# Four-layer sandwich on eight cores: feed-forward weights and the first half's normalisation prepared inside the attention section, residuals as one instruction a tile

## The chip, the cores and the metric

One Trainium2 chip, all eight cores, one program. Each core takes one of two batch rows whole (1024 tokens of 128 numbers) through the first attention and the first feed-forward part, and 256 tokens of it (its own) through the last layer. The metric is device microseconds of the slowest core, from one run to the next; a profiled execution gives, beside its own time, the span of each core from its first to its last instruction. A core has TensorE (PE), VectorE (DVE), ScalarE (ACT), GpSimd (POOL) and SyncE (SP, which issues the transfers); each works through its own instructions in order and waits on counters.

## The reference

```
x = data                                       # 2 x 1024 x 128
x = x + LN(attention0(LN(x)))                  # 16 heads of 64, softmax(q k^T / 8) v, then W_out
x = x + LN(ffn0(LN(x)))                        # sigmoid encoder 128->256, s2c 256->64, router with tanh,
                                               # best 2 of 8 experts (64->128 relu ->64), c2s 64->256 sigmoid,
                                               # decoder 256->128 sigmoid, LayerNorm with ln_g, ln_b
x = x + LN(attention1(LN(x)))                  # linear: (q k^T) v without softmax, 8 heads of 16
x = x + LN(ffn1(LN(x)))                        # best 2 of 8 experts, 128->512 gelu ->128
```

LN is a LayerNorm without weights: mean and variance of a token's 128 numbers. It does not see a constant added to all 128 numbers of a token.

## The kernel before

The program is two sections with a barrier of all engines between them (line 150 stands for its instructions): `attention` (L138) and `behind_attention` (L1146).

**Attention.** Pairs of heads, 8 of them, and two halves of 512 query tokens give 16 half steps (`HALVES`). A half step has four periods (`UNIT_PERIODS`), each with two key tiles: scores on TensorE, exponentials on ScalarE into a ring of eight probability tiles (`exponential`, L624), weighing on TensorE (`weigh`, L392). Beside them `places` (L85) lists by hand what else each period does: maxima for the next half step, projections, the products of sums. ScalarE writes a ring slot again only when TensorE has weighed it and its keys are summed. The key sums (L992) are GpSimd's, seven additions of 128x1024 a half step; in the last half step GpSimd adds head 0 and VectorE (`add_last_keys`, L873) head 1. From these sums TensorE makes the token sums (`sum_tokens`, L418), VectorE inverts them, and the last two half steps' outputs are added to `m.y` by `add_tokens` (L833), scaled by the inverses. The weights of the layers behind are loaded by SyncE in six portions in the middle of the attention (`load_ffn_weights`, L1114). At the attention's end ScalarE loads the table of the square root (L720).

**Behind the attention.** The 1024 tokens are two halves, p = 0 and 1, of four tiles of 128. At the section's start TensorE turns the linear attention's weights (`prepare_weights`, L1293) and runs filler products (`keep_warm`, L77); GpSimd clears and fills small tiles (L1248 to L1266) and subtracts the leading parts of the encoder's, router's and experts' weights (L1272), which ScalarE has copied as `w_hi` (L1627 to L1630); VectorE takes statistics of `m.y` for both halves, applies them to two tiles of each (ScalarE to the other two), adds the result to `m.x`, takes statistics of `m.x` and applies these likewise into `xn`. `Norms` (L996) holds the steps: `stats` (four L1008, four L1011, then a counter), `root` on ScalarE (L1019), `inverse` (L1026), `factors` (also the shift, L1031), `apply` (L1038) and `apply_scalar` (L1047). `Chain.link` makes VectorE wait for its own last instruction. Then, for both halves: `turn_x` (four transposes, L1290), the copy `xT_hi` on ScalarE and the rest `xT_lo` on VectorE (L1728), `encode` (six products, L1310 to L1312, sigmoids L1577), `condense` (two products with `s2c`, L1320; then ScalarE L1582, VectorE L1733), `route` (L1326), `gate`, and the experts. Behind the second feed-forward part's layer norm the same four steps add and normalise again (`again_apply`, `add_ffn`, `x_stats`, `x_apply`). GpSimd splits the last layer's weights into a leading part and a rest, eight tiles of 128x512 (L1275, L1277), each after its own load, which SyncE issues at the section's start (L1238). The last layer chooses experts with `pick_two` (L1052); ScalarE gives it a tanh after the seventh of its gelus (L1689).

The order of VectorE in the period loop of the attention is `first`, inversion, `second`, `early` and `late`, and then `add_last_keys` (L904 to L920). TensorE's order at the section's start:

```
prepare_weights()
keep_warm(nc, m, C[0], 9)
pe.wait_ge(s["root"][0], 2)
keep_warm(nc, m, C[0], 7)
for p in R2:
    turn_x(p)
for stage in (encode, condense):
    for p in R2:
        stage(p)
```

## Time and profile before

| | |
|---|---|
| median of 3 runs | 514.29 us (513.12 to 514.53) |
| the profiled execution | 513.11 us |
| its spans | 507.5 to 511.3 us; core 5 is the slowest, and its trace is read |
| busy, core 5 | TensorE 465.1 us, GpSimd 316.3, VectorE 282.7, ScalarE 264.5 |
| granted TensorE clock, mean | 0.969 in core 5, 0.967 to 0.977 in all |
| attention section | up to 386.8 us |
| section behind it | from 386.8 us to the end |

A row of the timeline has the start in us from the span's start, the time it takes, engine, line, operation, output<-inputs with partitions x elements and type, and a count where like instructions are merged; in brackets stands how long the engine sat idle before it and what released it. Rows of the chain that ended last carry start, time and what it was. The granted clock is a share of full speed: 1 is 2.4 GHz, 0.5 is 1.2 GHz.

### The profile page before, as it was taken

To read this page: it belongs to the slowest core of one execution; us is meant where nothing else is said; L and a number is where in the kernel's file an instruction comes from. 1 tells how busy PE (TensorE), PEld (TensorE's weight loads), DVE (VectorE), ACT (ScalarE), POOL (GpSimd) and SP (SyncE) were. 2 spreads that over 40 slices of the span, in tenths; PEclk is the share of its full clock that TensorE was granted. 3 is DMA by queue.
4 is the path that set the end of the run, shared out by engine and by line. 5 is a ranking of instruction groups with operands and counts; after the bars stand their busy time and mean duration, and the time that the engine had idled before them with its cause. 6 is when DMAs were issued, how large, how long until landed. Compare 5 with 4: busy or idle time off the path is not lost. (4 is left out here: it accounts for less than half of the span.)

```text
span 511.3 us, 7259 instructions; the slowest of 8 cores (507.5 to 511.3 us)
## 1 busy us (share of the span) xinstructions
PE 465.1 (91%) x2679; PEld 245.1 (48%) x2679; DVE 282.7 (55%) x520; ACT 264.5 (52%) x407; POOL 316.3 (62%) x183
## 2 busy tenths in 40 slices
PE   6899999989999998999999899999995699948995
PEld 2554444545444554444444454444552454515695
DVE  6465455646555464565546465465458545593523
ACT  3865455545554564465464555454435565342554
POOL 3538786868777986888888689788944922000000
PEclk9799999999999999999999999999995889988999
DMA  3200000201010010114101001000006600000000
GB/s 100 44 12 1 1 22 11 58 1 32 21 22 23 11 30 0 32 38 43 29 6 33 3 20 34 1 21 7 16 0 168 161 1 1 2 0 1 0 3 10
DMA packets 31575, 13.06 MB, mean 26 GB/s; under 512 B 17450, under 2 KB 28468, under 8 KB 31540
## 3 DMA queue, kind: packets, MB, share of 16 engines
q1 hardware_dynamic: 31540, 12.60, 10.3%
q8 instruction: 21, 0.34, 0.3%
q14 instruction: 14, 0.11, 0.1%
HBM read 12.34 MB, written 0.19 MB: 25 GB/s over the span
## 5 line engine op out<-in xcount | busy, mean ns | idle before, releaser
L992 POOL TENSOR_TENSOR key_sum<-key_sum,probs 128x1024 f32<-128x1024 f32 (+1 forms) x96 | 222.4, 2317 | 52.0 <-ACT probs L633 44.2
L777 DVE TENSOR_REDUCE maxima<-mx 128x2 f32<-128x1024 f32 x120 | 146.7, 1222 | 98.3 <-PE mx L337 98.2
L633 ACT ACTIVATE probs<-scores 128x1024 f32<-128x1024 f32 x128 | 124.3, 1023 | 63.3 <-PE scores L382 51.1
L403 PE MATMUL pv<-probs,v 128*64 128x512 f32 x512 | 123.8, 605 | 0.0
L337 PE MATMUL mx<-ka,q_hi 64*128 64x512 f32 x248 | 63.6, 509 | 12.1 <-DVE maxima L777 11.0
L403 PEld LDWEIGHTS pv<-probs,v 128*64 128x64 f32 x512 | 31.1, 136 | 55.1 <-issue 48.6
L382 PE MATMUL scores<-q_hi,kd_hi 64*128 64x512 f32 x256 | 54.1, 418 | 0.0
L382 PE MATMUL scores<-q_hi,kd_lo 64*128 64x512 f32 x256 | 50.7, 390 | 0.0
L382 PE MATMUL scores<-q_lo,kd_hi 64*128 64x512 f32 x256 | 50.5, 389 | 0.0
L337 PEld LDWEIGHTS mx<-ka,q_hi 64*128 64x128 f32 x248 | 23.5, 185 | 53.2 <-DVE maxima L777 34.2
L992 POOL TENSOR_TENSOR key_sum<-probs 128x1024 f32<-128x1024 f32 (+1 forms) x16 | 37.3, 2333 | 9.1 <-ACT probs L633 9.1
L81 PE MATMUL C_half<-ident_bf 128*128 128x512 bf16 x63 | 19.0, 441 | 9.4 <-ACT rstd_half L1019 9.2
L382 PEld LDWEIGHTS scores<-q_hi,kd_lo 64*128 64x128 f32 x256 | 24.2, 184 | 5.6
L639 ACT COPY raw<-pv 128x512 f32<-128x512 f32 x16 | 9.4, 587 | 33.6 <-PE pv L403 33.6
L382 PEld LDWEIGHTS scores<-q_lo,kd_hi 64*128 64x128 f32 x256 | 24.2, 185 | 5.2
L382 PEld LDWEIGHTS scores<-q_hi,kd_hi 64*128 64x128 f32 x256 | 24.4, 187 | 4.6 <-issue 2.4
L976 POOL TENSOR_TENSOR heads_out<-raw,inv_sum 128x512 f32<-128x512 f32 x14 | 17.9, 1279 | 12.1 <-DMA inv_sum<-inv_sums 11.9
L785 DVE SCALAR_TENSOR_TENSOR q_lo<-misc,b_qk,q_hi 128x512 fp32r<-128x512 f32 x14 | 10.5, 750 | 20.9 <-ACT q_hi L594 20.9
L653 ACT CAST shift<-misc 128x512 bf16<-128x512 f32 x16 | 9.4, 587 | 21.7 <-PE misc L356 21.7
L589 ACT ACTIVATE ka<-misc,b_qk 128x512 fp32r<-128x512 f32 x14 | 9.7, 692 | 14.7 <-PE misc L311 14.7
L316 PE MATMUL misc<-xT_hi,w_hi 128*128 128x512 f32 x32 | 16.3, 509 | 1.0 <-DVE w_lo L731 0.7
L438 PE MATMUL misc<-w_out,heads_out 128*128 128x128 f32 x112 | 16.2, 288 | 0.0
(338 smaller groups left out, 653.4 us busy)
## 6 DMA issues: line engine op xcount, KB each, us to landing
inv_sum<-inv_sums SPq DMA_DIRECT2D x28, 128.0 KB, 2.9
w_raw<-in_L_ffn_W_dram SPq DMA_DIRECT2D x8, 256.0 KB, 5.7
w<-in_L_ffn_W_dram SPq DMA_DIRECT2D x8, 256.0 KB, 6.9
w_raw<-in_L_attn_W_qkv_dram SPq DMA_DIRECT2D x8, 128.0 KB, 2.4
sum_cols<-row_sum SPq DMA_DIRECT2D x56, 1.0 KB, 1.7
x<-in_L_attn_data_dram SPq DMA_DIRECT2D x4, 128.0 KB, 3.5
probs<-in_L_attn_W_qkv_dram SPq DMA_DIRECT2D x2, 256.0 KB, 5.1
w_out<-in_L_attn_W_out_dram SPq DMA_DIRECT2D x1, 512.0 KB
```

The lines of the kernel that those rows point to most:

```text
L81: nc.tensor.matmul(bank[:, 0:BANK], m.ident_bf[:, :], m.ident_bf[:, :].unsqueeze(1).broadcast_to([P, TILES, P]), start=True, stop=True)
L316: nc.tensor.matmul(out[:, :], w_hi[:, j, :], xT_hi[:, cols], start=True, stop=False)
L337: last = nc.tensor.matmul(out[:, h, :], q_hi[st % 2][HALF[h], tok], ka[st % 2][HALF[h], C[kc]], start=True, stop=True)
L382: last = nc.tensor.matmul(out[:, h, :], keys[b][HALF[h], tok], queries[b][HALF[h], C[c]], start=restart and part == 0, stop=not restart an ...
L403: last = nc.tensor.matmul(pv[HALF[h], :], v[:, kt, cols], probs[:, u % RING, h, :], start=kt == 0, stop=kt == KEY_TILES - 1)
L438: last = nc.tensor.matmul(out[:, tok], heads_out[:, tok], w_out[:, half // 2, :], start=True, stop=True)
L589: return nc.scalar.activation(ka[st % 2][:, C[kc]], ps[:, :], ACT.Identity, bias=b_qk[:, st, 1:2])
L633: nc.scalar.activation(probs[:, u % RING, :, :], scores[u % 2][:, :, :], ACT.Exp, scale=HD ** -0.5).then_inc(s["exp_done"], 1)
L777: nc.vector.tensor_reduce(maxima[:, i // 2, :, i % 2], mx[:, :, :], X, ALU.max).then_inc(s["mx_free"], 1)
L785: nc.vector.scalar_tensor_tensor(out=q_lo[st % 2][:, C[c]], in0=misc[:, :], scalar=b_qk[:, st, 0:1], in1=q_hi[st % 2][:, C[c]].bitcast(F32 ...
L976: nc.gpsimd.tensor_tensor(heads_out[:, :], raw[:, :], inv_sum[:, :], ALU.mult).then_inc(s["normalised"], 1)
L992: nc.gpsimd.tensor_tensor(key_sum[half % 2][:, heads, :], old, probs[:, u % RING, heads, :], ALU.add).then_inc(s["keys_added"], 1)
```

## The change

- In the attention's last pair of heads ScalarE copies the leading parts of the weights behind two periods (n = 57 and 58), VectorE subtracts them and makes the small constants in periods 60 and 61 (`prepare_small`, `prepare_experts`), and TensorE turns the linear attention's weights in period 62 (`turn_weights`), with ScalarE copying them.
- GpSimd's clears and `select` move to just before its first key sum. It no longer sums keys in the last half step: VectorE adds both heads.
- VectorE takes the statistics of the first half of `m.y` in period 62, and behind the last key sum adds that half to `m.x`, takes its statistics and applies them to all four tiles, before the last half step's output is added to `m.y`. ScalarE's two roots for it stand around its copy of the last output, and the table load of L720 is gone as an instruction of its own.
- Behind the barrier the first half is turned, encoded and condensed first; the second half's normalisation goes on beside it, and its turning follows six filler products. The sixteen filler products at the start are gone.
- A residual is x + y * (1 / deviation), one instruction a tile (`add_residual`); the subtraction of the mean, a constant of the token, is left out, collected for the own tiles in `own_shift`, and added before the last sums. It replaces shift, application and sum at three places.
- GpSimd splits the last layer's weights from the section's start on.

The moved allocations of tiles and the lists of counters are left out here.

```diff
         if not nxt:
             second = [("token_proj", 2 * st)]
+            early = [("turn_weights", 0)]
...
-                pe.wait_ge(s["keys_added"], (half + 1) * 7)
                 if half == HALVES - 1:
                     pe.wait_ge(s["last_keys"], 7)
+                else:
+                    pe.wait_ge(s["keys_added"], (half + 1) * 7)
...
+                elif what == "turn_weights":
+                    pe.wait_ge(s["wo_ordered"], 1)
+                    out, f = take(name), m.ffn
+                    for c in range(3):
+                        nc.tensor.transpose(out[:, c * P:(c + 1) * P], f.qkv_raw[:, c, :], m.ident[:, :])
+                    nc.tensor.transpose(out[:, 3 * P:4 * P], f.wo_ordered[:, :], m.ident[:, :]
+                                        ).then_inc(s["misc_full"], 1)
...
+                elif what == "turn_weights":
+                    ps = got(name)
+                    nc.scalar.copy(f.qkv_T[:, :, :], ps[:, 0:3 * P].rearrange("p (c d) -> p c d", c=3))
+                    nc.scalar.copy(f.wo_T[:, :], ps[:, 3 * P:4 * P]).then_inc(s["misc_free"], 1)
...
+                if n == LAST * PERIODS + 1:
+                    act.wait_ge(s["ffn_loaded"], 16 * FFN_LOADS)
+                    nc.scalar.copy(f.e1_hi[:, :, :], f.e1_raw[:, :, :])
+                elif n == LAST * PERIODS + 2:
+                    nc.scalar.copy(f.enc_hi[:, :], f.enc_raw[:, :])
+                    nc.scalar.copy(f.r1_hi[:, :], f.r1_raw[:, :])
+                    nc.scalar.copy(f.dec_bias[:, :], f.dec_b[0:M0, :]).then_inc(s["w_hi"], 1)
+            first_half = Norms(nc, act, s, 0, m.eps)
+            first_half.root(m.n[0], TILES)
             fetch_out(HALVES - 1)
+            first_half.root(m.n[0], TILES)
...
-            nc.scalar.activation(sum_cols[:, 0:1], m.eps[:, 0:1], ACT.Sqrt)
...
                 wait(dve, s["last_keys"], kt - 1)
-                total = key_sum[(HALVES - 1) % 2][:, 1, :]
-                old = probs[:, (u - 1) % RING, 1, :] if kt == 1 else total
-                nc.vector.tensor_tensor(total, old, probs[:, u % RING, 1, :], ALU.add).then_inc(s["last_keys"], 1)
+                total = key_sum[(HALVES - 1) % 2][:, :, :]
+                old = probs[:, (u - 1) % RING, :, :] if kt == 1 else total
+                nc.vector.tensor_tensor(total, old, probs[:, u % RING, :, :], ALU.add).then_inc(s["last_keys"], 1)
...
+            def prepare_small():
+                dve.wait_ge(s["w_hi"], 1)
+                nc.vector.tensor_tensor(f.enc_lo[:, :], f.enc_raw[:, :], f.enc_hi[:, :].bitcast(F32), ALU.subtract)
+                nc.vector.tensor_tensor(f.r1_lo[0:M0, :], f.r1_raw[0:M0, :], f.r1_hi[0:M0, :].bitcast(F32), ALU.subtract)
+                nc.vector.tensor_tensor(f.dec_bias[REST_ROW, :], f.dec_b[REST_ROW, :],
+                                        f.dec_bias[REST_ROW, :].bitcast(F32), ALU.subtract)
+                nc.vector.tensor_copy(f.wo_ordered[:, :].rearrange("p (d h) -> p d h", h=HEADS1),
+                                      f.wo[:, :].rearrange("p (h d) -> p d h", h=HEADS1)).then_inc(s["wo_ordered"], 1)
+                for e in range(EXPERTS):
+                    nc.vector.memset(f.rank[:, e:e + 1], float(EXPERTS - e))
+                nc.vector.tensor_reduce(f.same_head[:, :], m.ident[:, :].rearrange("p (d h) -> p h d", h=HEADS1), X,
+                                        ALU.add)
+            def prepare_experts():
+                nc.vector.tensor_tensor(f.e1_lo[0:M0, :, :], f.e1_raw[0:M0, :, :], f.e1_hi[0:M0, :, :].bitcast(F32),
+                                        ALU.subtract)
...
                 for name in early + late:
                     fetch(name)
+                if n == (HALVES - 1) * UNIT_PERIODS:
+                    prepare_small()
+                elif n == (HALVES - 1) * UNIT_PERIODS + 1:
+                    prepare_experts()
+                elif n == (HALVES - 1) * UNIT_PERIODS + 2:
+                    dve.wait_ge(s["mx_free"], in_mx[("token_proj", NORMAL)] + 1)
+                    first_half.stats(m.n[0], [m.y[:, t, :] for t in range(TILES)])
                 if n >= (HALVES - 1) * UNIT_PERIODS:
                     for kt in (2 * n % KEY_TILES, 2 * n % KEY_TILES + 1):
                         if kt > 0:
                             add_last_keys(kt)
+            x = [m.x[:, t, :] for t in range(TILES)]
+            first_half.inverse(m.n[0], TILES)
+            add_residual(nc, m, ch, 0, [m.y[:, t, :] for t in range(TILES)], 0)
+            first_half.stats(m.n[0], x)
             invert_tokens(HALVES - 1)
+            first_half.inverse(m.n[0], TILES)
+            first_half.apply(m.n[0], x, [m.xn[0][:, t, 0:P] for t in range(TILES)], range(TILES)
+                             ).then_inc(s["xn_vector"], 1)
             add_tokens(("token_proj", HALVES - 1))
         @block.gpsimd
...
+            f = m.ffn
+            nc.gpsimd.memset(f.e1_lo[:, :, :].bitcast(F32), 0.0)
+            nc.gpsimd.memset(f.r1_lo[:, :].bitcast(F32), 0.0)
+            for p in range(2):
+                nc.gpsimd.memset(m.xn[p][:, :, P:P + 2], 1.0)
+            made = inv_sum[0:EXPERTS, :].rearrange("e (k two m) -> e k two m", two=2, m=M0)
+            nc.gpsimd.memset(made, 0.0).then_inc(s["select"], 1)
...
+            nc.gpsimd.tensor_copy(f.select[:, :, :, :], made).then_inc(s["select"], 1)
+            nc.gpsimd.memset(f.two_rows[:, :].bitcast(F32), 0.0).then_inc(s["two_rows"], 1)
+            pool.wait_ge(s["two_rows"], 1)
+            for row in (LEAD_ROW, REST_ROW):
+                nc.gpsimd.memset(f.two_rows[row, :].bitcast(F32), 1.0).then_inc(s["two_rows"], 1)
+            pool.wait_ge(s["two_rows"], 3)
+            pool.wait_ge(s["select"], 3)
...
                     pool.wait_ge(s["misc_full"], in_misc[("proj", half - 1)] + 1)
                 nc.gpsimd.tensor_tensor(heads_out[:, :], raw[:, :], inv_sum[:, :], ALU.mult).then_inc(s["normalised"], 1)
-            for half in range(HALVES):
-                heads = slice(0, 1 if half == HALVES - 1 else 2)
...
-            nc.gpsimd.memset(e1_lo[:, :, :].bitcast(F32), 0.0)
-            nc.gpsimd.memset(r1_lo[:, :].bitcast(F32), 0.0).then_inc(s["split"], 1)
-            pool.wait_ge(s["split"], 1)
-            pool.wait_ge(s["w_hi"], 1)
-            for lo, raw, hi in ((enc_lo[:, :], w.enc_raw[:, :], enc_hi[:, :]),
-                                (r1_lo[0:M0, :], w.r1_raw[0:M0, :], r1_hi[0:M0, :]),
-                                (e1_lo[0:M0, :, :], w.e1_raw[0:M0, :, :], e1_hi[0:M0, :, :])):
-                nc.gpsimd.tensor_tensor(lo, raw, hi.bitcast(F32), ALU.subtract).then_inc(s["split"], 1)
+            pool.wait_ge(s["xn_vector"], 1)
...
-            def prepare_weights():
-                pe.wait_ge(s["ffn_loaded"], 16 * FFN_LOADS)
-                for c in range(3):
-                    nc.tensor.transpose(D[1][:, c * P:(c + 1) * P], w.qkv_raw[:, c, :], m.ident[:, :])
-                pe.wait_ge(s["wo_ordered"], 1)
-                nc.tensor.transpose(D[1][:, 3 * P:4 * P], wo_ordered[:, :], m.ident[:, :]).then_inc(s["weights_turned"], 1)
...
-            prepare_weights()
-            keep_warm(nc, m, C[0], 9)
-            pe.wait_ge(s["root"][0], 2)
-            keep_warm(nc, m, C[0], 7)
-            for p in R2:
-                turn_x(p)
-            for stage in (encode, condense):
-                for p in R2:
-                    stage(p)
+            turn_x(0)
+            encode(0)
+            condense(0)
+            keep_warm(nc, m, C[1], 6)
+            turn_x(1)
+            encode(1)
+            condense(1)
...
+            pe.wait_ge(s["scaled_scalar"], 1)
             keep_warm(nc, m, C[0], 8)
...
-            for p in R2:
-                norms[p].root(n[p], TILES)
-            act.wait_ge(s["weights_turned"], 1)
-            nc.scalar.copy(qkv_T[:, :, :], D[1][:, 0:3 * P].rearrange("p (c d) -> p c d", c=3))
-            nc.scalar.copy(wo_T[:, :], D[1][:, 3 * P:4 * P]).then_inc(s["weights_T"], 1)
-            for p in R2:
-                apply_half(p, list_of(half(m.y, p)), list_of(post[p])).then_inc(s["post_scalar"], 1)
...
-            for p in R2:
-                norms[p].root(n[p], TILES)
-            for p in R2:
-                apply_half(p, list_of(half(m.x, p)), list_of(xn[p])).then_inc(s["xn_scalar"], 1)
...
+            norms[1].root(n[1], TILES)
+            take_x(0)
+            norms[1].root(n[1], TILES)
+            encode(0)
+            apply_half(1, list_of(half(m.x, 1)), list_of(xn[1])).then_inc(s["xn_scalar"], 1)
+            condense(0)
+            take_x(1)
+            encode(1)
+            condense(1)
+            for p in R2:
+                route(p)
...
-            for p in R2:
-                norms[p].root(n[p], TILES)
-            for p in R2:
-                again(p)
-            for p in R2:
-                norms[p].root(n[p], TILES)
+            for _ in range(2):
+                for p in R2:
+                    norms[p].root(n[p], TILES)
...
-            nc.scalar.activation(n[1].rstd[:, 0:1], m.eps[:, 0:1], ACT.Gelu)
+            nc.scalar.activation(n[1].shift[:, 0:1], m.eps[:, 0:1], ACT.Gelu)
...
+def add_residual(nc, m, ch, p, src, which):
+    w = m.n[p]
+    if p == 0:
+        nc.vector.scalar_tensor_tensor(
+            out=m.own_shift[:, which, :], in0=w.mv[:, 0:OWN_TILES, 0], scalar=-1.0, in1=w.rstd[:, 0:OWN_TILES],
+            op0=ALU.mult, op1=ALU.mult)
+    for t in range(TILES):
+        x = m.x[:, p * TILES + t, :]
+        last = nc.vector.scalar_tensor_tensor(out=x, in0=src[t], scalar=w.rstd[:, t:t + 1], in1=x,
+                                              op0=ALU.mult, op1=ALU.add)
+    ch.link(last)
...
+            def residual(p, src, which):
+                norms[p].inverse(n[p], TILES)
+                add_residual(nc, m, ch, p, list_of(src), which)
+            norms[1].stats(n[1], list_of(half(m.y, 1)))
+            split_x(0)
+            residual(1, half(m.y, 1), 0)
+            x_stats(1)
+            x_apply(1)
+            condense(0)
+            split_x(1)
+            condense(1)
             find_gates()
             split_gates(0)
             weigh(0, 0)
...
             again_stats(0)
             finish_second()
             again_stats(1)
-            for stage in (again_apply, add_ffn, x_stats, x_apply):
+            for p in R2:
+                residual(p, post[p], 1)
+            for stage in (x_stats, x_apply):
                 for p in R2:
                     stage(p)
...
             ch.link(nc.vector.tensor_tensor(post1[:, :, :], by_tile(A[0], OWN_TILES), over_tiles(w.bo, OWN_TILES), ALU.add))
             norms[0].stats(n[0], list_of(post1, OWN_TILES))
             norms[0].factors(n[0], OWN_TILES)
-            ch.link(norms[0].apply(n[0], list_of(post1, OWN_TILES), list_of(xn1, OWN_TILES), range(OWN_TILES)))
-            ch.link(nc.vector.tensor_tensor(own, own, xn1[:, :, :], ALU.add))
+            for t in range(OWN_TILES):
+                last = nc.vector.scalar_tensor_tensor(out=own[:, t, :], in0=post1[:, t, :], scalar=n[0].rstd[:, t:t + 1],
+                                                      in1=own[:, t, :], op0=ALU.mult, op1=ALU.add)
+            ch.link(last)
+            ch.link(nc.vector.tensor_tensor(m.own_shift[:, 2, :], m.own_shift[:, 1, :], n[0].shift[:, 0:OWN_TILES], ALU.add))
             norms[0].stats(n[0], list_of(own, OWN_TILES))
             norms[0].factors(n[0], OWN_TILES)
             norms[0].apply(n[0], list_of(own, OWN_TILES), list_of(xn1, OWN_TILES), range(OWN_TILES)).then_inc(s["xn1"], 1)
...
                 nc.vector.tensor_scalar(g1.weight1[:, :], g1.gap[:, :], 0.5, 0.5, ALU.mult, ALU.add)
                 ch.link(nc.vector.tensor_scalar(g1.weight2[:, :], g1.gap[:, :], -0.5, 0.5, ALU.mult, ALU.add))
+            ch.link(nc.vector.tensor_tensor(m.own_shift[:, 2, :], m.own_shift[:, 2, :], m.own_shift[:, 0, :], ALU.add))
+            for t in range(OWN_TILES):
+                last = nc.vector.tensor_scalar(own[:, t, :], own[:, t, :], m.own_shift[:, 2, t:t + 1], None, ALU.add)
+            ch.link(last)
             pick_two(nc, ch, g1, logits1, None, rank, s["gap1"], s["tanh1"], halves_of_tanh).then_inc(s["gates1"], 1)
             dve.wait_ge(s["gates1"], 1)
             for e in range(EXPERTS):
```

## Rows read from the trace of the kernel before

**Rows 1.** The page, part 1: busy time of TensorE, its share, its instructions
```profile
PE 465.1 (91%) x2679; PEld 245.1 (48%) x2679; DVE 282.7 (55%) x520; ACT 264.5 (52%) x407; POOL 316.3 (62%) x183
```
**Rows 2.** The chain that ended last, 378 to 412: start us, us, what
```profile
395.69 1.61 DVE shift L1031
397.30 1.96 DVE xn_half L1038 x2
...
401.26 1.11 PE A_half L1290 x4
402.38 0.43 PE B_half L1310
...
404.67 0.23 PE B_half L1310
...
406.05 3.59 PE D_half L1320 x8
...
411.18 0.45 PE A_half L1326
```
**Rows 3.** Timeline, attention's end: start, us, engine, operation, count [idle before <-releaser]
```profile
373.36 2.29 DVE L828 SCALAR_TENSOR_TENSOR y<-mx,inv_tok,y 128x128 f32<-128x128 f32 x8 [1.62 <-PE mx L449]
...
377.22 3.44 POOL L992 TENSOR_TENSOR key_sum<-key_sum,probs 128x512 f32<-128x512 f32 x2 [1.66 <-ACT probs L633]
...
380.40 0.59 ACT L639 COPY raw<-pv 128x512 f32<-128x512 f32 x1 [2.35 <-PE pv L403]
...
380.72 1.95 PE L426 MATMUL misc<-ones,key_sum 128*128 128x1 f32 x16 [0.36 <-POOL key_sum L992]
...
382.59 1.16 PE L449 MATMUL mx<-w_out,raw 64*128 64x128 f32 x16
...
385.02 1.28 ACT L720 ACT_TABLE_LOAD   x1
385.11 0.69 DVE L844 TENSOR_TENSOR y<-y,heads_out 128x512 f32<-128x512 f32 x1
```
**Rows 4.** Timeline, start of the second section
```profile
386.82 0.88 DVE L1008 BATCH_NORM_STATS2 stats_half<-y 128x6 f32<-128x128 f32 x4 [1.02 <-PEq L150]
...
388.14 0.30 ACT L1019 ACTIVATE rstd_half<-mv,eps 128x4 f32<-128x4 f32 x1 [1.62 <-DVE mv L1011]
```
**Rows 5.** Timeline of GpSimd: its first key sum, its last clear
```profile
34.09 2.35 POOL L992 TENSOR_TENSOR key_sum<-probs 128x1024 f32<-128x1024 f32 x1 [3.34 <-ACT probs L633]
...
390.52 0.30 POOL L1266 MEMSET r_lo<- 128x64 f32 x1
```
**Rows 6.** Timeline, VectorE: a sum of 256 elements in the last layer
```profile
474.31 0.42 DVE L1864 TENSOR_TENSOR x<-x,decoded_half 128x256 f32<-128x256 f32 x1
```
**Rows 7.** Timeline, VectorE: four instructions of the residual's kind
```profile
449.92 1.13 DVE L1781 SCALAR_TENSOR_TENSOR post_half<-post_half,rstd_half,ln_b 128x128 f32<-128x128 f32 x4
```
**Rows 8.** Timeline, ScalarE: the encoder's first sigmoid
```profile
404.31 0.69 ACT L1577 ACTIVATE spikes_half<-B_half,enc_b 128x512 f32<-128x512 f32 x1
```
**Rows 9.** Stretches of core 6: busy of PE, PEld, DVE, ACT, POOL, PEclk, DMA share, GB/s
```profile
386.00:400.00 14.00, 9.47 (x24) 3.50 (x24) 13.41 (x51) 6.77 (x19) 10.22 (x18) 0.50 0.92 257
```
**Rows 10.** Timeline, GpSimd: first of eight pairs that split the last layer's weights
```profile
397.23 0.60 POOL L1275 CAST w_hi<-w_raw 128x512 fp32r<-128x512 f32 x1
397.91 1.26 POOL L1277 TENSOR_TENSOR w_lo<-w_raw,w_hi 128x512 fp32r<-128x512 f32 x1
```
**Rows 11.** Transfers issued from 386 to 387.2: count, KB each, median us to landing
```profile
w_raw<-in_L_ffn_W_dram SPq DMA_DIRECT2D x2, 256.0 KB, 4.5
```
**Rows 12.** Timeline, VectorE behind the first feed-forward part
```profile
454.90 0.14 DVE L1026 RECIPROCAL rstd_half<-rstd_half 128x4 f32<-128x4 f32 x1
...
458.17 0.87 DVE L1008 BATCH_NORM_STATS2 stats_half<-x 128x6 f32<-128x128 f32 x4
```
**Rows 13.** Timeline, VectorE: after the wait for ScalarE's tanh in the last choice of experts
```profile
483.81 0.17 DVE L1875 TENSOR_SCALAR g_weight<-g_gap 128x2 f32<-128x2 f32 x1 [1.61 <-ACT g_gap L1692]
```
**Rows 14.** A stretch of the profiled core, columns as in rows 9
```profile
414.00:418.00 4.00, 4.00 (x12) 3.17 (x13) 2.85 (x13) 2.36 (x4) 0.00 (x0) 0.57 0.00 0
```

155 lines of the change are left out of this document (52 added, 103 removed).

## Prediction

> **What bounds the kernel now.** I read three views in order. The page first: TensorE is busy for 91% of the span [rows 1], so inside the attention's steady steps nothing that the change moves to VectorE, ScalarE or GpSimd can shorten the run. Next the chain of work that ended last, in the stretch the change touches. From the start of the second section at 386.8 us to 401.2 us it lies on VectorE, on both halves' normalisations one after the other, and only then does it pass to TensorE, at half speed first (0.43 us a product, later 0.23), to reach the second half's router product at 411.18 us [rows 2]. That is 24.4 us from the section's start. Three pieces of the chain are swollen: a scale-and-shift on 128x4 numbers takes 1.61 us, two 128x128 applications 1.96. Last the timeline of the attention's end: GpSimd's last key sum ends at 380.66, TensorE's two groups of products follow, VectorE ends at 385.80, ScalarE at 386.52 with a table load, and the next section starts 0.25 us later [rows 3, 4].
>
> So the question is how much of the 24.4 us goes, and what the tail of the attention pays for it.
>
> **The early part.** GpSimd's clearing and selecting (small instructions from 386.8 to 390.8 us, some 4 us) moves ahead of its first key sum, where it sits idle 3.34 us already [rows 5]; the first sum starts about 0.5 us late, and the next one had another idle gap. I take nothing. If the gaps were not there, 4 us of lag would still have a ring of eight probability tiles, some 18 us of work, ahead of it. ScalarE's copies of the router's, encoder's and experts' weights (about 2 us in two steps) and the 0.75 us copy of the turned weights stand behind the exponentials of their steps, in which ScalarE waits for scores anyway; what is queued behind them is the next exponential, not yet due. Value nothing, bound 0 to +0.5 us.
>
> **The attention's last step.** TensorE gains four transposes, 0.7 us, in the step before the last; they delay its last weighing from 380.4 to about 381.1, which is hidden if the key sums end later still. They do. Both heads' sums of the last half now sit on VectorE: seven instructions of 128x1024. The trace has 0.69 us for 512 elements a partition [rows 3] and 0.42 for 256 [rows 6], which is 0.27 us for every 256 beyond 0.15, so an estimate of 1.23 us each, 8.6 in all. VectorE's queue from the 373.36 row on: token products 2.29, ends at 375.65 [rows 3]; statistics of the first half, 1.3 from the first of them to the root behind them [rows 4], ends at 377.0; four key sums, ends at 381.95. GpSimd ended the same work at 380.66, so TensorE's summing is 1.3 us late: it runs 381.95 to 383.9 (1.95), and the raw product to 385.1 (1.16) [rows 3].
> Meanwhile VectorE does what it did not do before: inverse and a small product 0.35, four residual instructions 1.13 [rows 7], statistics 1.3 (384.75), the reciprocal of the sums 0.2, the second inverse after ScalarE's 0.3 us root [rows 4] (385.3), four applications about 1.15 (386.45), then the old tail of four instructions 1.13 and one of 0.69: 388.3. The root's table load (1.28) now lies behind the last exponential, ends near 380.3, and is hidden by the wait for the last weighing; the old one after the end is gone. Its 0.7 us between VectorE's end and ScalarE's end is therefore saved, and the section starts at 388.3 + 0.25 = 388.55. Term: **+1.8 us**. Bounds: +1.1 if TensorE's groups, not VectorE, come last, +3 if the key sums run at 1.4 us each and the root is waited for.
>
> **The section's front.** I walk it from its start, t. VectorE: statistics of the second half 1.3, root 0.3 on ScalarE (t+1.7). TensorE turns the first half at once, 1.11 at half clock [rows 2]; copy 0.59 on ScalarE and subtraction 0.69 on VectorE [rows 3] give t+2.9, and the six encoder products at 0.43 end at t+5.9. VectorE: inverse, four residuals 1.13, statistics 1.3: t+5.55; root t+5.9. Behind that root, in ScalarE's order, stand the sigmoids of the half that is ready: here the change adds a wait. The load of their table, 1.28, is now bare: t+7.2, first sigmoid 0.69 [rows 8] t+7.9. TensorE condenses the first half, 3.59 for both halves at full clock [rows 2], so about 1.9 with its latency: t+9.8; then six filler products 1.3, turn 0.5, copy, subtraction, first encoder products 0.9, sigmoids 1.3, condensing 1.9, ScalarE 0.7 and VectorE 0.75: route of the second half at t+18.1.
> That is at full clock. Before the change, filler products lead TensorE up to full speed ahead of the turning; now none stand there, and the first condensing comes after waits. At half clock it takes 1.75 us more. The nearest rows go both ways: in the profiled core the spacing fell from 0.43 to 0.23 during the encoder products, and core 6 was at 0.50 through a whole 14 us of this stretch, fillers and all [rows 2, 9]. I take half clock for that one group: t+19.85. Term: 24.4 - 19.85 = **-4.55 us**, bounds -6.3 (full clock) and -2.8 (half clock also in encoding and condensing the second half).
>
> **Contention.** GpSimd's split of the last layer's weights alternates 0.60 and 1.26 us [rows 10], and the swollen VectorE rows at 395.69 and 397.30 each end where one of these, or the 2.4 us one before, ended [rows 2, 10]: such a VectorE instruction gets one turn per GpSimd instruction. After the change GpSimd starts as soon as the first weight tile has landed, 4.5 us after issue [rows 11], so at t+4.5. The four residuals run t+3.1 to t+4.25: just ahead. The scale, shift and applications at t+5.9 do meet it, up to 2.2 us more, but TensorE comes for them only at t+11. Value nothing, bound 0 to +2.7 (four instructions, one turn each; two turns take 1.92, so 3.84 less the 1.13 that they cost alone).
> The Trainium skill, SBUF — State Buffer, section Who interferes with whom, says that a VectorE instruction with two SBUF inputs contends with a GpSimd one that reads SBUF and that whoever issues first holds the shared pair for its whole length. It speaks against this change, since the residual in one instruction has two SBUF inputs and GpSimd now starts earlier; if the weights landed first the sum would be 2.7 us worse, which is the second rival below. By this rule, the trace agrees with its 1.61 us for a 128x4 instruction.
> Another page gives a price that would matter: the Trainium skill, ScalarE: Activation LUTs, section What ACT_TABLE_LOAD costs, has 2.66 us with the drain for a switch of table. By it the load behind the root would cost 1.4 more and the gain would be 2.1. The trace's 1.28 is used, with the next sigmoid directly behind it.
>
> **Residuals later on.** Behind the first feed-forward part the stretch from 454.90 to 458.17 [rows 12] (two halves: inverse, shift, applications, ScalarE's share, sum) becomes two inverses, one small product and eight instructions at 0.28: 2.85 against 3.27, **-0.4 us**. In the last layer the application 0.6 and the sum 0.42 [rows 6] become two instructions 0.57 and one of 0.2: **-0.3 us**. The correction of the own tiles, about 0.8 us ahead of the choice of experts, is covered: VectorE sits there 1.61 us for ScalarE's tanh, which ScalarE issues after its seventh gelu [rows 13]. Without that cover it costs 0.8.
>
> **Sum.** +1.8 - 4.55 - 0.4 - 0.3 = -3.45 us against the profiled execution (513.11 us, span 511.3): 509.7. That execution was 1.2 us below the median 514.29; against the median I forecast **510.8 us**. A measurement of this kernel can tell about 0.3%, 1.5 us, from no change: faster is below 512.7, slower above 515.8.
>
> **The rivals.**
> 1. Warm front: full clock from the first encoder products on, and perhaps one dip less later (TensorE ran 414 to 418 at 0.57 [rows 14], where the products stand at 0.43 for 0.23, some 1.6 us). 514.29 - 5.2 = 509.1, with the dip 507.5. For it: the profiled core rose during twelve encoder products [rows 2], and six stand here. Against: nothing leads up any more. 0.15.
> 2. Contention: the residuals meet GpSimd's split, 510.8 + 2.7 = 513.5. For it: 0.25 us of margin between t+4.25 and t+4.5. Against: four and a half microseconds to landing is measured with the same issues ahead. 0.15.
> 3. The tail eats it, or the change does not do what it says: the queue of VectorE in the last two steps ends 2 us later than worked out and the section starts near 390.5, 512.8, or the first half's early normalisation finds ScalarE still waiting for the second half's root and only the weights' preparation counts, 514. Middle 513.3. Against: the waits in the rows add up without that. 0.12.
> 4. Slower: TensorE stays at half clock from the attention's end through the second half's condensing, routing and gates, because the front has idle gaps of 2 us and no filler. Price beyond the forecast: filler 1.3, turn 0.5, encoding 0.7, condensing 1.75, and router, first experts and gates 1.7, together 6: 516.8. It decides if the granted clock has not risen when the first half is condensed. For it: core 6 [rows 9]. Against: the profiled core rose during its encoder products [rows 2]. 0.08.
>
> **How the numbers follow.** The forecast (509.4 to 512.4) has 0.50. Range 507.8 to 514.2: down to the warm case with the dip, up past rivals 2 and 3; about 0.18 stays outside, nearly all above. Faster: 0.48 of the forecast, 0.15, and 0.07 of rivals 2 and 3: 0.70. Slower 0.08. The rest, 0.22, is within 0.3%.
>
> **What would show it.** VectorE's last key sum ending near 382, its end near 388.3, the section's start near 388.5; the key sums at 1.2 us. The second half's route 20 us after the section's start. The table load bare ahead of the first sigmoid. Residual instructions at 0.28 us, not 1. A granted clock of 1 by the filler. Wrong would be: GpSimd late for an exponential in the first halves, the chain still on VectorE between the section's start and the first turning, or the last layer's choice of experts late for its turning.

## The result, and the profile after

The changed kernel runs in 512.28 us (median of 19 runs) beside 513.99 for the kernel before (20 runs): ratio 0.9974, 95% interval 0.9963 to 0.9986, a gain of 1.3 us by the ratio where 3.5 was forecast. The interval lies below 1, so it is faster; at 0.26% the gain is just under the 0.3% that the prediction took for the smallest that can be told from no change. Medians and ratios here and below leave out six executions (one of the changed kernel, the others in three of the experiments) in which the cores of one die or both showed a lower granted clock and the time was 2 to 12% longer. The profiled execution took 513.84 us; its slowest core, 4, spans 512.1.

The page of the kernel after, first line, busy times, and the granted clock in 40 slices:
```profile
span 512.1 us, 7194 instructions; the slowest of 8 cores (506.4 to 512.1 us)
...
PE 465.7 (91%) x2669; PEld 245.2 (48%) x2669; DVE 288.7 (56%) x529; ACT 260.6 (51%) x396; POOL 302.6 (59%) x173
...
PEclk9799999999999999999999999999995679979999
```
Against [rows 1] TensorE's busy time has not fallen (465.1), and the clock row has a hole of three slices (5, 6, 7, from 384 us): TensorE crosses most of the changed stretch at half clock.

The page can't say where time went, since the start of the first exponential of the half steps differs from core to core and between the two kernels by up to 2.4 us (30.3 to 32.7), for reasons that lie ahead of the change. So I cut every core's timeline at the same instructions and took means of eight cores, in us: *tail*, from VectorE's last sum into y from the projections (L822, now L845) to the section's first statistics; *front*, from there to the second half's router product (L1326, now L1396); *experts*, to the last decoded copy; *later norms*, to the last layer's first product over the normalised rows; *Gram*, from there to its first transposes; *own*, to the first product of the last experts.

| | tail | front | experts | later norms | Gram | own |
|---|---|---|---|---|---|---|
| before | 23.18 | 24.59 | 35.80 | 14.82 | 2.22 | 12.79 |
| after | 25.04 | 22.57 | 34.97 | 14.37 | 1.86 | 12.49 |
| difference | +1.86 | -2.02 | -0.83 | -0.45 | -0.36 | -0.30 |
| forecast | +1.8 | -4.55 | 0 | -0.4 | 0 | -0.3 |

Three terms of the sum came out to a tenth of a microsecond. The front missed by 2.5. Sum: -2.10. Of it, later first exponentials (31.93 against 31.17 on the mean) take 0.76 and the stretch from there to the tail, 332.0 for 331.8, takes 0.2. That leaves 1.1 us in the mean span of these two executions; 1.3 is what all runs give.

The tail, in the timeline of core 4 after (start us, us, engine, line, operation, count, idle before and its releaser), which answers to [rows 3, 4]:
```profile
364.93 0.69 DVE L845 TENSOR_TENSOR y<-misc,y 128x512 f32<-128x512 f32 x1 [3.90 <-PE misc L440]
...
374.63 2.29 DVE L851 SCALAR_TENSOR_TENSOR y<-mx,inv_tok,y 128x128 f32<-128x128 f32 x8 [0.42 <-PE mx L451]
...
378.15 5.18 DVE L905 TENSOR_TENSOR key_sum<-key_sum,probs 128x1024 f32<-128x1024 f32 x4
...
379.93 1.28 ACT L1096 ACT_TABLE_LOAD   x1
...
383.39 2.57 PE L428 MATMUL misc<-ones,key_sum 128*128 128x1 f32 x16 [1.18 <-DVE key_sum L905]
...
383.53 1.13 DVE L1141 SCALAR_TENSOR_TENSOR x<-y,rstd_half,x 128x128 f32<-128x128 f32 x4
...
385.88 2.08 PE L451 MATMUL mx<-w_out,raw 64*128 64x128 f32 x16
...
388.01 1.12 DVE L851 SCALAR_TENSOR_TENSOR y<-mx,inv_tok,y 128x128 f32<-128x128 f32 x4 [0.26 <-PE mx L451]
...
389.31 0.69 DVE L867 TENSOR_TENSOR y<-y,heads_out 128x512 f32<-128x512 f32 x1 [0.18 <-ACT heads_out L741]
```
VectorE's last key sum ends 1.2 us after TensorE could have begun, the table load is hidden, and the section begins at 390.33. The two groups on TensorE take 2.57 and 2.08, not 1.95 and 1.16: half clock, before the section has begun. That is so in three cores (3, 4 and 7), whose tails are 25.2 to 25.4; in the other five the groups take 1.95 and 1.16, and the tail is 24.9.

The front, in the chain that ended last, core 4 after (start us, us, what), which answers to [rows 2]:
```profile
390.33 0.88 DVE stats_half L1085 x4
...
393.26 2.98 DVE x L1141 x4
...
397.90 1.28 ACT L1640
...
399.20 0.70 ACT spikes_half L1640
...
399.94 3.68 PE D_half L1391 x4
403.62 2.10 PE C_half L81 x6
405.71 0.45 PE A_half L1371 x4
...
409.29 1.95 PE D_half L1391 x4
...
412.77 0.45 PE A_half L1396
```
The same four residual instructions that take 1.13 us at 383.53 take 2.98 at 393.26, and everything to the route hangs behind them. The timeline of the same core, and then that of core 1, say who was beside them:
```profile
393.26 2.97 DVE L1141 SCALAR_TENSOR_TENSOR x<-y,rstd_half,x 128x128 f32<-128x128 f32 x4
393.51 0.61 POOL L1356 CAST w_hi<-w_raw 128x512 fp32r<-128x512 f32 x1 [3.13 <-DMA w_raw<-in_L_ffn_W_dram]
...
394.20 1.27 POOL L1358 TENSOR_TENSOR w_lo<-w_raw,w_hi 128x512 fp32r<-128x512 f32 x1
```
```profile
390.29 0.61 POOL L1356 CAST w_hi<-w_raw 128x512 fp32r<-128x512 f32 x1 [2.73 <-DMA w_raw<-in_L_ffn_W_dram]
390.44 3.92 DVE L1141 SCALAR_TENSOR_TENSOR x<-y,rstd_half,x 128x128 f32<-128x128 f32 x4
```
In core 4 GpSimd starts 3.2 us behind the section's start, when the first weight tile lands, and catches the residuals on their way. In five cores (1, 2, 3, 5, 6) it starts at 2.7 to 2.9, ahead of the first residual at 2.93, and the four take 3.88 to 4.05. The mean of the eight cores is 3.53, which is 2.40 more than 1.13.

The forecast had GpSimd at 4.5, from the profiled core of the kernel before [rows 11]. The first tile's own time from issue to landing, in that core (5) and in core 1 of the same execution:
```profile
w_raw<-in_L_ffn_W_dram SPq DMA_DIRECT2D x1, 256.0 KB, 4.4
```
```profile
w_raw<-in_L_ffn_W_dram SPq DMA_DIRECT2D x1, 256.0 KB, 3.0
```
Six of its eight cores have 3.0 to 3.7 there, and two, the profiled one among them, 4.4 and 4.5. The number was right for its core, and that core was one of the two latest.

### The profile page after: what moved, and what is told of

Read it like the earlier page. It is cut to its first block and busy times, and to the rows that moved or that the text cites. A ratio compares the mean times of both kernels' runs of the same rounds, so it can differ in the third digit from the quotient of the medians.

```text
span 512.1 us, 7194 instructions; the slowest of 8 cores (506.4 to 512.1 us)
## 1 busy us (share of the span) xinstructions
PE 465.7 (91%) x2669; PEld 245.2 (48%) x2669; DVE 288.7 (56%) x529; ACT 260.6 (51%) x396; POOL 302.6 (59%) x173
## 5 line engine op out<-in xcount | busy, mean ns | idle before, releaser
L1069 POOL TENSOR_TENSOR key_sum<-key_sum,probs 128x1024 f32<-128x1024 f32 x90 | 214.1, 2379 | 42.9 <-ACT probs L642 35.6
L338 PEld LDWEIGHTS mx<-ka,q_hi 64*128 64x128 f32 x248 | 23.5, 185 | 53.9 <-DVE maxima L800 34.8
L1069 POOL TENSOR_TENSOR key_sum<-probs 128x1024 f32<-128x1024 f32 x15 | 35.6, 2376 | 3.0 <-ACT probs L642 2.8
L383 PEld LDWEIGHTS scores<-q_hi,kd_lo 64*128 64x128 f32 x256 | 24.2, 184 | 5.6
L383 PEld LDWEIGHTS scores<-q_lo,kd_hi 64*128 64x128 f32 x256 | 24.3, 185 | 5.1
L81 PE MATMUL C_half<-ident_bf 128*128 128x512 bf16 x53 | 15.8, 437 | 7.3 <-ACT rstd_half L1096 7.2
L1096 ACT ACTIVATE rstd_half<-mv,eps 128x4 f32<-128x4 f32 (+1 forms) x13 | 3.8, 296 | 26.6 <-DVE mv L1088 26.6
```

Of the source, the lines that this page charges most:

```text
L81: nc.tensor.matmul(bank[:, 0:BANK], m.ident_bf[:, :], m.ident_bf[:, :].unsqueeze(1).broadcast_to([P, TILES, P]), start=True, stop=True)
L338: last = nc.tensor.matmul(out[:, h, :], q_hi[st % 2][HALF[h], tok], ka[st % 2][HALF[h], C[kc]], start=True, stop=True)
L383: last = nc.tensor.matmul(out[:, h, :], keys[b][HALF[h], tok], queries[b][HALF[h], C[c]], start=restart and part == 0, stop=not restart an ...
L1069: nc.gpsimd.tensor_tensor(key_sum[half % 2][:, :, :], old, probs[:, u % RING, :, :], ALU.add).then_inc(s["keys_added"], 1)
```

## The experiments

All kernels ran beside the kernel before on the same chips; the intervals are of the ratio to it.

**GpSimd's split one stage later.** From the kernel after, the wait ahead of the split is for both applications, not for the first (VectorE counts the one of the attention and the one of the front):
```diff
-            pool.wait_ge(s["xn_vector"], 1)
+            pool.wait_ge(s["xn_vector"], 2)
```


> The changed kernel, but GpSimd begins to split the last layer's weights only after the second half of tokens is normalised (it waits for the second count instead of the first). My theory: the four residual instructions of the second half took 2.97 us instead of 1.13 because the first weight tile had landed 3.1 us after the section's start and each then waited for one GpSimd instruction. So here they take 1.13 us, and the stretch from the section's start to the second half's route, 22.57 us as the mean of eight cores, falls by about 1.8 to 20.8. Rival (TensorE's clock alone makes the front long, VectorE has slack): the residuals fall to 1.13 but the stretch stays within 0.4 us of 22.57. Second rival (GpSimd's splitting is late for something further on): the stretch shortens and a later one grows.

Measured: 508.85 us, ratio 0.9910 (0.9894 to 0.9926). Timeline of its core 4:
```profile
390.99 1.14 DVE L1141 SCALAR_TENSOR_TENSOR x<-y,rstd_half,x 128x128 f32<-128x128 f32 x4
...
394.10 0.60 DVE L1115 TENSOR_SCALAR xn_half<-x,mv,rstd_half 128x128 f32<-128x128 f32 x2
394.76 0.61 POOL L1356 CAST w_hi<-w_raw 128x512 fp32r<-128x512 f32 x1 [6.66 <-DVE xn_half L1115]
```
The residuals are back at 1.14, the applications at 0.60 (2.04 after), and the mean front is 19.75 us, 2.82 less, where 1.8 less was expected. The expectation took core 4's 1.84 us of waiting; the mean of eight cores is 2.40, and the first condensing, which now begins 2.40 us sooner, also takes 3.18 instead of 3.63. The applications are no rival here: in the kernel after they end at 401.3 in core 4, and TensorE turns that half only at 405.5. The prediction's number for the front was 19.85; the eight cores lie between 18.17 and 21.03. GpSimd's 3.5 us of lost time are waited for nowhere: experts 34.77 (34.97 after).

**More fillers on TensorE.** Four filler products ahead of the first half's encoding and eight ahead of its condensing:
```diff
             turn_x(0)
+            keep_warm(nc, m, C[1], 4)
             encode(0)
+            keep_warm(nc, m, C[1], 8)
             condense(0)
```


> The changed kernel with filler products on TensorE in its two idle gaps at the section's front: four between the first half's turning and its encoding, eight between encoding and condensing. My theory: the granted clock rises before the first condensing, which then takes 1.9 us instead of 3.7, and the six fillers behind it 1.3 instead of 2.1; the stretch from the section's start to the second half's route falls from 22.57 to about 20.0, though the residuals still take 3 us. Rival (the contention is all of it): the stretch stays within 0.5 us of 22.57, because what TensorE saves it waits for the sigmoids. If the fillers outlast the gaps, the stretch grows instead by what they outlast.

Measured: 510.83, ratio 0.9961 (0.9941 to 0.9982); fronts of 19.6 to 20.0 in three cores and 21.6 to 22.5 in five, mean 21.40 (22.57 after), where 20.0 was expected: between the theory and its rival. With the residuals late, the clock alone gives 1.2 us. The three short fronts are cores whose residuals took 2.6 to 3.0 us, and the first condensing then takes 1.93; in the four whose residuals took 3.8 or more, full clock is lost again in the longer wait, and it takes 3.1 to 3.6. (The fifth long front, with residuals of 2.95 us, has 2.58.)

**Both.** Split later; fillers 4, 5 and 6. This is the kernel "with both mends" of the later runs.

> Both: the later split, and fillers, four ahead of the encoding and five behind it (the gap is shorter by the contention that goes). If the two causes add up, the stretch from the section's start to the second half's route is 18.1 to 18.6 us, which is the full-clock sum of the prediction, and the run is about 4 us faster than the changed kernel: near 0.990 of the kernel before. If only one of them is real, it equals the better of the two single runs.

Measured: 507.15, ratio 0.9877 (0.9861 to 0.9894). The front is 18.16 to 18.19 in all eight cores; the prediction's walk at full clock had t+18.1. The stretches (us, busy of PE, PEld, DVE, ACT, POOL, granted clock, DMA share, GB/s) of core 4, first after, then here:
```profile
391.00:396.00 5.00, 3.22 (x8) 1.85 (x7) 4.09 (x12) 0.77 (x2) 2.41 (x3) 0.50 0.86 203
396.00:400.00 4.00, 0.19 (x2) 0.06 (x1) 3.53 (x13) 2.38 (x4) 3.76 (x6) 0.50 0.92 264
400.00:405.00 5.00, 5.00 (x8) 1.27 (x9) 1.95 (x2) 1.91 (x4) 4.84 (x6) 0.50 1.11 293
```
```profile
391.00:396.00 5.00, 4.03 (x12) 2.12 (x11) 3.75 (x18) 1.94 (x3) 0.61 (x1) 0.76 1.04 234
396.00:400.00 4.00, 3.62 (x14) 1.47 (x14) 0.74 (x1) 2.35 (x5) 3.84 (x5) 1.00 1.05 315
```
After, TensorE was nearly idle for 4 us (0.19) while it waited for the late sigmoids; it then ran at 0.50 until 405. Here it never waits long, and is at 1.00 from 396.

**No fillers.** The kernel after without the six between the halves (`keep_warm(nc, m, C[1], 6)` taken out).

> The changed kernel without its six fillers behind the first condensing. If they only cost, 2.1 us of a half-clock TensorE ahead of the second half's turning, the stretch from the section's start to the second half's route falls by about 2 us to 20.5. If they are what lifts the clock for the second half, its encoding and condensing run at half clock, 0.7 and 1.75 us longer, and the stretch stays near 22.5 to 23; the experts behind may also run slower.

Measured: 510.96, ratio 0.9953 (0.9936 to 0.9969); front 22.38, no more than with them (22.57). Six fillers that start at half clock cost 2.1 us in the chain above (1.3 to 2.4 in the other cores). Without them the second half's condensing takes 3.0 to 3.5 us in three cores, for 1.93 in all eight with them. What they buy is what they cost.

**The weights' preparation alone.** Onto the kernel before, only that part: copies, splits and transposes of the small weights in the last step. Norms, residuals, key sums and the section's order stay.
```diff
+                if n == LAST * PERIODS + 1:
+                    act.wait_ge(s["ffn_loaded"], 16 * FFN_LOADS)
+                    nc.scalar.copy(m.ffn.e1_hi[:, :, :], m.ffn.e1_raw[:, :, :])
...
+                if n == (HALVES - 1) * UNIT_PERIODS:
+                    prepare_small()
+                elif n == (HALVES - 1) * UNIT_PERIODS + 1:
+                    prepare_experts()
...
-            prepare_weights()
```


> The kernel before with one part alone: the small weights of the feed-forward part are copied, split and turned in the attention's last step; normalisation, residuals, key sums and the order of the section as before. Theory (GpSimd's split of the weights, free to start at once, begins about 3.2 us after the section's start and takes turns with VectorE's applications and sums of two SBUF inputs): the front goes from 24.6 to 26 or more, 8 or more of VectorE's instructions show over 0.9 us, and the run is at 514.5 to 517, no faster than before. Rival (the weights' preparation is where the gain of the change comes from): front 23.1, run at 512.5.

Measured: 516.12, ratio 1.0054 (1.0037 to 1.0071): slower than before, as the theory of contention had it. Its front is 27.34 us, 2.75 more than before, though it has less to do. Timeline of its core 4:
```profile
389.63 2.09 DVE L1101 TENSOR_SCALAR post_half<-y,mv,rstd_half 128x128 f32<-128x128 f32 x2
389.68 0.61 POOL L1322 CAST w_hi<-w_raw 128x512 fp32r<-128x512 f32 x1 [2.64 <-DMA w_raw<-in_L_ffn_W_dram]
...
393.70 2.65 DVE L1741 TENSOR_TENSOR x<-x,post_half 128x512 f32<-128x512 f32 x2
...
396.38 0.87 DVE L1071 BATCH_NORM_STATS2 stats_half<-x 128x6 f32<-128x128 f32 x4
...
399.99 2.04 DVE L1101 TENSOR_SCALAR xn_half<-x,mv,rstd_half 128x128 f32<-128x128 f32 x2
```
The preparation was what kept GpSimd from its split: the split began 10.4 us behind the section's start [rows 4, 10], and here 2.7. Now the split falls on the applications and sums. The statistics beside it keep their 0.87.

**The same, with the split held back.** One line more, `pool.wait_ge(s["xn_vector"], 2)`, ahead of the split.

> The run with the weights' preparation alone, and in addition GpSimd waits for VectorE's last application of the front before it splits the last layer's weights. Theory of contention: the front is 1.5 us or more shorter than in the run without this wait, and also shorter than the 24.6 us of the kernel before, since there GpSimd met VectorE in it too: 22.5 to 23.5, run at about 512.5. Rival (contention is small here): the two runs agree within 0.5 us.

Measured: 510.62, ratio 0.9940 (0.9919 to 0.9961); front 21.30. One wait takes 6.0 us off the front, more than expected (22.5 to 23.5): the same rows are 0.60, 1.42 and 0.60. On three runs this kernel is at least as fast as the whole change (0.9974, 0.9963 to 0.9986), with none of its norms and residuals.

**The kernel before with that wait alone.**

> The kernel before with a single wait added and nothing of the change: GpSimd begins to split the last layer's weights only after VectorE's last application of the front. Contention theory: the two pairs of applications (2.03 and 1.54 us) return to 0.6 each and one scale-and-shift from 0.37 to 0.16, so the front goes from 24.6 to about 22.1 us and the run from 513.5 to 511; the one wait then gives as much as the whole change did. Rival (the pairs are slow for another reason, or the split itself, late by some 2 us, is waited for later): front or the stretch behind it unchanged in sum, run within 0.5 us of the kernel before.

Measured: 511.33, ratio 0.9970 (0.9953 to 0.9987); front 22.65 (24.59 before; 22.1 was expected), experts 35.49. Timeline of its core 4:
```profile
395.72 1.47 DVE L1031 SCALAR_TENSOR_TENSOR shift<-mv,rstd_half 128x4 f32<-128x4 f32 x1
397.11 0.59 DVE L1038 TENSOR_SCALAR xn_half<-x,mv,rstd_half 128x128 f32<-128x128 f32 x2
```
A line of synchronisation gives what the change gave. The applications of 1.96 in [rows 2] are at 0.59; the scale-and-shift of 1.61 stays slow (1.47), beside GpSimd's subtraction for the experts' weights (2.34 us; both end at 397.2).

**The tail: who sets it?** First, fillers there: five ahead of the last sum over the keys, eight behind the last raw product, on the kernel with both mends.

> The kernel after with GpSimd's split behind the residuals and applications, the front's fillers (4, 5, 6), and in addition five filler products ahead of the last sum over the keys and eight behind the last raw product, in TensorE's own idle time. Theory (TensorE lost its full clock in the waits of the attention's last step, and VectorE sets the end there): the last sum and raw product return from 2.08 and 2.57 us to 1.95 and 1.16, the tail shortens by only 0.2 to 0.5 us, the section begins at full clock and its front goes from 18.17 to about 17.2: together 1.2 to 1.5 us under the run without these fillers, about 505.8. Rival (the clock is not to be had there, because the stretch before has too many gaps): front and tail unchanged, 507.1, or 0.3 to 0.6 us more where the fillers stand in the way of the sum.

Measured: 508.97, ratio 0.9911 (0.9884 to 0.9938). The products take 1.95 and 1.16 in all cores, but the tail stays at 24.90, and the front is 18.17 in six cores, not 17.2, and 19.81 in two. Neither expected gain came. There was little to win in the tail: without these fillers only one core of eight had both groups at half clock, and two the second one in part. In the others TensorE is done 3.4 us ahead of the section's start either way, and VectorE is still at its applications. In the front the first transposes take 0.6 instead of 1.1, and the first condensing still waits for VectorE's norms and ScalarE's sigmoids until 7.8 us.

Second, less on VectorE: GpSimd adds key tiles 1 to 4 of the last half step, VectorE 5 to 7.

> The same base (split behind the residuals, fillers 4, 5, 6), and the key sums of the last half step shared: GpSimd adds key tiles 1 to 4 of both heads, VectorE 5 to 7. Theory (VectorE's queue of key sums at 1.3 us each is what makes the tail 1.8 us longer than before): its first key sum starts behind the statistics and only three stand there, so the last one ends 1.3 us sooner, TensorE's sum and raw product with it, and the tail goes from 24.9 to about 23.6: run at 505.8. Rival (TensorE's last products at half clock and what stands behind them set the tail, or GpSimd's sums of both heads, 2.35 us each, contend with VectorE's new work): tail 24.9 or more, run at 507.1 or above.

Measured: 507.93, ratio 0.9889 (0.9870 to 0.9908), tail 24.84. Timeline of its core 4:
```profile
365.06 2.38 DVE L913 TENSOR_TENSOR r_lo<-r_raw,r_hi 64x64 fp32r<-64x64 f32 x1
...
367.50 8.29 POOL L1069 TENSOR_TENSOR key_sum<-key_sum,probs 128x1024 f32<-128x1024 f32 x3
...
367.75 2.33 DVE L916 COPY wo_ordered<-wo 128x128 f32<-128x128 f32 x1
```
Of the two rivals it is the one with GpSimd: a subtraction of 64x64 and a copy each wait for a whole key sum, and the subtraction for the experts takes 2.86 us where it took 1.21. VectorE reaches its last three sums 14.5 us behind the tail's start; with both mends it reaches its last four at 13.2. So the last one ends at 18.3 for 18.4, and sharing gains nothing that can be measured.

Third, the preparation one unit sooner, in VectorE's idle 3.9 us ahead of the last step (with both mends and the gates' fillers of the next run):
```diff
-                if n == (HALVES - 1) * UNIT_PERIODS:
+                if n == (HALVES - 1) * UNIT_PERIODS - 1:
                     prepare_small()
-                elif n == (HALVES - 1) * UNIT_PERIODS + 1:
                     prepare_experts()
```


> The run with the later split and the fillers of front and gates, and VectorE's preparation of the small weights one unit sooner, in its idle 3.9 us ahead of the last step. Theory A (VectorE's queue restarts at the wait for the other half's token products, 15 us before the section's end, and from there holds key sums, residuals, statistics, applications without a gap; what stands ahead of that wait costs nothing): tail unchanged at 24.9 us. Theory B (the preparation is what makes the tail longer, as the run with the weights alone, 24.36 against 23.18, suggests): tail at 23.7 or less, run at 505.8. A third way: it meets GpSimd's key sums there, each instruction waits up to 2.4 us for one, and VectorE is late for the projection: the tail is 1 us longer or more.

Measured: 510.02, ratio 0.9934 (0.9920 to 0.9949). The tail starts at 367.19 us on the mean instead of 363.83: the disturbance of the expectation's third way, though it falls ahead of the tail. The tail's 24.85 is a mean of four cores at 24.0 to 24.3 and four at 25.5 to 25.9. Timeline of core 7:
```profile
362.22 4.88 POOL L1068 TENSOR_TENSOR key_sum<-key_sum,probs 128x1024 f32<-128x1024 f32 x2
...
362.35 2.38 DVE L914 TENSOR_TENSOR dec_bias<-dec_b,dec_bias 1x128 fp32r<-1x128 f32 x1
364.75 2.48 DVE L916 COPY wo_ordered<-wo 128x128 f32<-128x128 f32 x1
```
A subtraction on one partition, 128 elements, takes 2.38 us, because one of GpSimd's 2.44 us sums is ahead of it. In core 4 of the kernel after only the first of the preparation's instructions meets such a sum (2.33 us). Theory A or B can't be read from a run with this disturbance, but the rows of the kernels themselves decide. VectorE's next work behind the preparation is the token products (374.63 in the tail above), which wait for TensorE. They begin 9.7 us behind the tail's start in all eight cores after, and at 9.7 in seven of eight before (9.9 in one). So in the kernel after the preparation is covered, as theory A has it.

Fourth, two of the first half's four applications on ScalarE, with five fillers ahead of the last sum and four behind the last raw product.

> The kernel after with the later split, the fillers of the front (4, 5, 6) and of the gates (2 and 2), five filler products ahead of the attention's last sum and four behind its last raw product, and the last two of the first half's four applications on ScalarE. Theory (in the tail TensorE at half clock and VectorE's queue bind together, so fillers alone could not shorten it; taking both away does): VectorE saves 0.55 of applications and pays 0.16 for the shift, TensorE's last products come 1.2 us sooner, so the tail goes from 24.9 to 24.4 or 24.5 us, all else as in the run with the gates' fillers: 506.5 against 507.0. Rival (ScalarE, between the root and the sum of the heads, becomes the last): tail at 24.9 to 25.5.

Measured: 507.81, ratio 0.9895 (0.9880 to 0.9910), tail 24.91: the rival. Timeline of its core 3:
```profile
386.20 0.88 ACT L740 ACTIVATE xn_half<-x,shift,rstd_half 128x128 f32<-128x128 f32 x2 [0.51 <-DVE shift L983]
...
386.99 1.11 ACT L748 ACTIVATE heads_out<-mx,inv_tok 128x128 f32<-128x128 f32 x4
388.20 0.69 DVE L874 TENSOR_TENSOR y<-y,heads_out 128x512 f32<-128x512 f32 x1 [0.49 <-ACT heads_out L748]
```
VectorE now waits 0.49 us for ScalarE. Each engine relieved here puts the next one in its place; what would shorten the tail stays open.

**Fillers at the gates.** On the kernel with both mends, two behind each half's first expert:
```diff
                 route(p)
                 expert_hidden(0, p)
+                keep_warm(nc, m, B[0], 2)
```


> The kernel after with the later split and the front's fillers (4, 5, 6), and two filler products more behind each half's router product and first expert, where TensorE idles 0.5 us and then has sixteen tiny products. Theory (the loss of full clock at 409 to 413 us, in seven of eight cores of the run without these, follows the idle and tiny products around the router): the stretch from the second half's route to the decoded rows goes from 35.9 to 34.4 us in most cores and the run to 505.8 to 506.5 against 507.1; the fillers themselves cost 0 to 0.5. Rival (the dip comes from elsewhere, or moves): stretch unchanged or longer, run at 507 to 508.

Measured: 506.99, ratio 0.9875 (0.9860 to 0.9890). A stretch of core 1, without and then with them, in which the columns are as above:
```profile
410.00:414.00 4.00, 4.00 (x12) 2.90 (x11) 2.67 (x12) 2.76 (x6) 0.47 (x1) 0.64 0.00 0
```
```profile
410.00:414.00 4.00, 4.00 (x26) 3.57 (x27) 1.83 (x9) 2.39 (x5) 2.13 (x3) 1.00 0.00 0
```
The dip is gone in seven cores, and their experts' stretch is 34.8 us where it was 35.4 or more in six; without fillers and without the dip it is 34.4 in the other two, so they cost 0.5 of the 1.5 that they bring. The run gains nothing that can be measured: its tails are 0.2 us longer and start 0.35 us later, for which no run gives a reason. These two kernels, at 0.9875 and 0.9877, are the best of the study: 5 us under the kernel after.

## Why the prediction was wrong

**The early part: right.** GpSimd's clearing and ScalarE's copies cost nothing that shows: from the first exponential to the tail's start it is 331.8 us before, 332.0 after, and 331.8 to 332.0 in the runs built on the kernel after, but for the one with the earlier preparation.

**The attention's last step: right, size and path.** +1.86 for +1.8, key sums of 1.30 for 1.23. TensorE's last sum starts 1.4 us later behind the tail's start than before (18.4 for 17.0, forecast 1.3), and VectorE's queue is what it waits for. Half clock in three cores, which the walk did not have, adds 0.35 to 0.5 us there. The run with the weights alone seems to speak against this: its tail is 24.36 although each engine still adds one head. But its delay is another. Its core 4:
```profile
362.36 0.69 DVE L841 TENSOR_TENSOR y<-misc,y 128x512 f32<-128x512 f32 x1 [3.88 <-PE misc L439]
...
366.43 1.24 DVE L912 COPY wo_ordered<-wo 128x128 f32<-128x128 f32 x1
...
373.30 2.28 DVE L847 SCALAR_TENSOR_TENSOR y<-mx,inv_tok,y 128x128 f32<-128x128 f32 x8
```
There GpSimd still adds keys, the preparation meets its sums (the copy takes 1.24 us for 0.27), and the token products begin 10.9 us behind the tail's start for 9.7. So it is in five cores of eight; in the other three the tail is 23.7 to 24.2, and GpSimd's last key sum ends 0.6 us later than before. Neither delay is in the kernel after, whose token products begin at 9.7 and whose GpSimd adds no keys there.

**The front: wrong, and the step that failed is "Contention ... Value nothing".** It rested on "just ahead": residuals at t+3.1 to t+4.25, GpSimd at t+4.5. Measured: residuals from t+2.9, GpSimd from t+2.7 to t+3.3. The four instructions took 3.53 us instead of 1.13 on the mean of eight cores, 2.58 to 4.05 in single ones, which is +2.40 (+1.45 to +2.92) beside the stated bound of +2.7. With GpSimd held back, and nothing else changed, the mean front is 19.75 for the 19.85 forecast; so this step carries the whole miss, 2.7 us against t+19.85. Of the 2.82 us that the wait brings back, 2.40 is the residuals' own waiting, and 0.4 is the first condensing: TensorE, idle for longer, went through all of it at or near half clock (3.63 us on the mean, 3.18 with GpSimd held back). My second rival was this mechanism, with its own price of 2.7 us, at 0.15. A margin of 0.25 us, on a landing time read in one core where six of eight had 3.0 to 3.7, should have made the collision the likelier case.

That 19.75 and 19.85 agree to a tenth is in part luck. The walk's listed terms from t+9.8 on add up to t+18.4, not to the t+18.1 written, and the half clock that it puts on one group of products is in the eight cores a mix, with fronts from 18.17 to 21.03.

The rule of the Trainium skill, SBUF — State Buffer, section Who interferes with whom, from which the prediction had its second rival, was the better guide: its exclusive lock for the whole length of an instruction agrees with the 3.92 for four residuals and with the 2.38 us of a 1x128 subtraction.

**Half clock in the first condensing: right.** 3.68 us for four products in core 4, 3.42 to 3.68 in all, against 1.95 later. The reason given, that before the change fillers had TensorE at full speed ahead of the turning, does not hold: there too it turned at half clock [rows 2].

**The bare table load: right.** 1.28 and the sigmoid directly behind it, in the chain above. The Trainium skill, ScalarE: Activation LUTs, section What ACT_TABLE_LOAD costs, has 2.66 us for a switch, of which 1.28 is the load and the rest a drain. The trace agrees with the load and shows no drain: the root ends 0.01 us ahead of the load and the sigmoid starts 0.02 behind it, and the measurement decides.

**Later residuals and the last layer: right.** -0.45 and -0.30; the correction of the own tiles was covered as worked out: VectorE's wait for ScalarE's tanh is 0.89 us where it was 1.61 [rows 13].
```profile
480.49 0.48 DVE L1911 TENSOR_SCALAR x<-x,own_shift 128x128 f32<-128x128 f32 x2
...
484.55 0.17 DVE L1906 TENSOR_SCALAR g_weight<-g_gap 128x2 f32<-128x2 f32 x1 [0.89 <-ACT g_gap L1743]
```
**Not in the sum:** experts -0.83 and Gram -0.36. The experts' stretch is 34.4 us in six cores after (35.9 and 37.5 in the others), and 35.4 to 36.0 in all before; Gram is 1.86 in all cores after, and 3.3 in two before. Why fewer cores lose time there after, no run tells. These gains made the miss look smaller than it is.

## What to carry to other kernels

When work is taken off an engine, ask what that work was holding back. Here the preparation of the weights had kept GpSimd from a stream of instructions of 0.6 and 1.3 us until VectorE was nearly done; moved away alone, it made the kernel slower, and one wait that puts the stream behind VectorE's last instruction gave in the kernel before all that the whole change gave. A short VectorE instruction of the kinds that waited here is priced, beside such a stream, by the length of GpSimd's instruction, not by its own. And where an order hangs on a landing time, it is read in all cores and not in the profiled one.
